# Second layer of a recommendation top with examples on the partitions

**Profiler page.** One profiled execution on the slowest core, in us unless ns is written; L12 is line 12 of the kernel. 1 busy time (PEld: TensorE's weight loads), 2 busy tenths in 40 slices (PEclk: granted clock), 3 DMA queues, 4 the chain that ended last, 5 costly groups with the idle time before them and its releaser, 6 DMA issues.

```text
span 95.6 us, 1178 instructions; the slowest of 8 cores (93.0 to 95.6 us)
## 1 busy us (share of the span) xinstructions
PE 76.9 (80%) x447; PEld 56.6 (59%) x447; DVE 50.7 (53%) x79; ACT 36.5 (38%) x71; POOL 41.0 (43%) x48
## 2 busy tenths in 40 slices
PE   5944990029005999999999999989999999999992
PEld 1234990027001334935888887656568788999980
DVE  5680299864001000237789779999977772000131
ACT  2352000530001010439866689888765542000130
POOL 0530377777777770005679589997200000000000
PEclk9997599855555559999999999999999999999999
DMA  1885098100010000006999900000000000000000
GB/s 39 79 264 192 20 296 336 11 6 4 7 7 14 7 7 3 0 0 206 347 287 373 412 26 0 10 0 0 0 0 0 0 0 7 0 0 0 0 0 0
DMA packets 1719, 7.08 MB, mean 74 GB/s; under 512 B 593, under 2 KB 1074, under 8 KB 1458
## 3 DMA queue, kind: packets, MB, share of 16 engines
q1 hardware_dynamic: 722, 6.25, 19.6%
q10 hardware_dynamic: 288, 0.58, 2.4%
q0 software_dynamic: 704, 0.18, 2.0%
HBM read 7.01 MB, written 0.00 MB: 73 GB/s over the span
## 4 chain that ended last, share of the span: by engine, by line
PE 55%; DVE 15%; POOL 11%; DMA 10%; issue 5%; ACT 2%; SPq 0%
PE x_ps L297 11%; DVE sq_l L637 11%; POOL raw L284 10%; PE x_ps L455 9%; DMA small_sb<-small_tables 7%; PE sum_ps L340 4%; PE tr_ps L403 3%; PE x_ps L361 3%; DVE sq_h L634 3%; PE x_ps L358 3%; DMA raw<-table,ids_sb 2%; PE x_ps L359 2%; PE sum_ps L317 2%; PE x_ps L385 2%; PE tr_ps L317 2%
## 5 line engine op out<-in xcount | busy, mean ns | idle before, releaser
L284 POOL DMA_INDIRECT raw<-table,ids_sb x22 | 21.1, 961 | 14.3 <-issue 5.5
L291 POOL CAST sq_h<-sq 128x512 fp32r<-128x512 f32 x22 | 19.7, 916 | 12.6 <-ACT sq L497 12.2
L637 DVE TENSOR_TENSOR sq_l<-sq,sq_h 128x512 fp32r<-128x512 f32 x24 | 20.6, 908 | 2.0 <-POOL sq_h L291 1.8
L297 PE MATMUL x_ps<-zeros 128*128 128x512 bf16 x44 | 15.4, 503 | 6.9 <-DMA raw<-table,ids_sb 5.7
L497 ACT ACTIVATE sq<-sum_ps 128x512 f32<-128x512 f32 x28 | 16.3, 596 | 6.2 <-PE sum_ps L340 6.0
L297 PEld LDWEIGHTS x_ps<-zeros 128*128 128x128 bf16 x44 | 4.9, 122 | 14.5 <-DMA raw<-table,ids_sb 6.2
L340 PE MATMUL sum_ps<-et,pairs_sb 78*128 78x512 f32 x28 | 11.6, 421 | 0.0
L361 PE MATMUL x_ps<-sq_l,w0h 128*128 128x512 f32 x24 | 10.1, 421 | 0.1
L358 PE MATMUL x_ps<-sq_h,w0h 128*128 128x512 f32 x24 | 9.7, 403 | 0.0
L359 PE MATMUL x_ps<-sq_h,w0l 128*128 128x512 f32 x24 | 9.5, 394 | 0.0
L618 DVE TENSOR_TENSOR emb<-raw,emb 128x272 fp32r<-128x272 f32 (+3 forms) x4 | 1.3, 322 | 14.7 <-ACT emb L486 14.7
(11 more groups left out here) (90 smaller groups left out, 104.1 us busy)
## 6 DMA issues: line engine op xcount, KB each, us to landing
top_in<-top_pack SPq DMA_DIRECT2D x1, 3844.0 KB, 14.6
w_in<-w_pack SPq DMA_DIRECT2D x1, 1500.5 KB, 7.8
small_sb<-small_tables ACTq DMA_DIRECT2D x1, 496.0 KB, 7.4
small_sb<-small_tables SPq DMA_DIRECT2D x1, 480.0 KB, 7.9
raw<-table,ids_sb POOLq DMA_INDIRECT x22, 2.3
small_sb<-small_tables SPq DMA_DIRECT2D x1, 256.0 KB, 7.2
consts_sb<-consts ACTq DMA_DIRECT2D x1, 72.5 KB, 2.5
ids_sb<-ids SPq DMA_DIRECT2D x1, 19.5 KB, 2.2
```

What stands on the lines that cost most here:

```text
L284: nc.gpsimd.indirect_dma_start(raw[:, f, :], None, tables[f - SMALL], bass.IndirectOffsetOnAxis(ids_sb[:, f:f + 1], 0)).then_inc(gathered[ ...
L291: nc.gpsimd.tensor_copy(sq_h[u % RING][:, :], sq[u % RING][:, :]).then_inc(high_pool, 1)
L297: nc.tensor.matmul(x1_ps[2][:, :], zeros[:, 0:P], zeros[:, :], start=True, stop=True)
L637: nc.vector.tensor_tensor(sq_l[u % RING][:, :], sq[u % RING][:, :], sq_h[u % RING][:, :].bitcast(F32), ALU.subtract).then_inc(low_ready, 1)
```

**Timings so far.**

- time, median of 3 runs: 98.79 us
- the profiled execution's own time: 97.72 us
- its span on the slowest core (of 8, 93.0 to 95.6 us): 95.6 us
- PE busy: 76.9 us (80%)
- DVE busy: 50.7 us (53%)
- ACT busy: 36.5 us (38%)
- POOL busy: 41.0 us (43%)
- chain that ended last, by engine: PE 55%, DVE 15%, POOL 11%, DMA 10%

**Computes.**

```python
def _rec(x_emb, W0, W1):
    x, outs = x_emb, []
    for W in (W0, W1):
        inter = (x[:, :, None, :] * x_emb[:, None, :, :]).reshape(B, x.shape[1] * F, D)
        x = jnp.einsum('bid,hi->bhd', inter, W)
        outs.append(x.sum(axis=-1))
    return jnp.concatenate(outs, axis=-1)
z = _rec(e, W0, W1)                          # 256 per example
h = jnp.concatenate([z, dense_ctx], axis=1)  # 272
h = jnp.maximum(h @ W_top1 + b_top1, 0.0)    # 512
h = jnp.maximum(h @ W_top2 + b_top2, 0.0)    # 256
y = h @ W_top3                               # 1
```

**Modification.** The second layer of the top is turned: `h1` becomes the stationary operand and the 256 columns of `wt2` stream, so that `h2` comes out with the 128 examples on the partitions and the 256 features along the columns of one bank. Its bias is a product of a row of ones with the row `b_top2`, issued at the head of the top's products. The two relus, the products with `wt3` and the copy of `y` go; one VectorE instruction takes the maximum with 0, multiplies by `wt3` (now repeated on all 128 partitions) and sums along the columns. The score then is 128 partitions by 1. The packed load grows by 508 columns, and VectorE fills `ones` at the start.

```diff
-for cols in (FIELDS * H, KT1 * HID1, MT1 * HID2, MT2, MT1, MT2, B):
+for cols in (FIELDS * H, KT1 * HID1, MT1 * HID2, HID2, MT1, HID2, B):
...
-        bt2 = top_in[:, TOP_AT[5]:TOP_AT[6]]
+        bt2 = top_in[0:1, TOP_AT[5]:TOP_AT[6]]
...
-        h2 = sb("h2", [P, MT2, B])
-        y = sb("y", [1, B])
+        ones = sb("ones", [1, B])
+        h2 = sb("h2", [B, HID2])
+        y = sb("y", [B, 1])
...
-        h2_ps = sum_ps
-        y_ps = tr_ps[1]
+        h2_ps = tr_ps[1]
...
             sp.wait_ge(y_ready, 1)
-            sp.dma_start(out.rearrange("b o -> o b"), y[:, :]).then_inc(y_stored, 16)
+            sp.dma_start(out, y[:, :]).then_inc(y_stored, 16)
...
             pe.wait_ge(g_out_act, PIECES * ROUNDS - 1)
             pe.wait_ge(g_out_dve, PIECES * ROUNDS - 1)
+            nc.tensor.matmul(h2_ps[0:B, 0:HID2], ones[:, :], bt2, start=True, stop=False)
             for m in range(MT1):
...
                 pe.wait_ge(h1_act if k % 2 == 0 else h1_dve, k // 2 + 1)
-                for m in range(MT2):
-                    mm = nc.tensor.matmul(h2_ps[m][:, 0:B], wt2[:, k, m * P:(m + 1) * P], h1[:, k, :],
-                                          start=(k == 0), stop=(k == MT1 - 1))
-                    if k == MT1 - 1:
-                        mm.then_inc(h2_full, 1)
-            for m in range(MT2):
-                pe.wait_ge(h2_act if m == 0 else h2_dve, 1)
-                mm = nc.tensor.matmul(y_ps[0:1, 0:B], wt3[:, m:m + 1], h2[:, m, :], start=(m == 0),
-                                      stop=(m == MT2 - 1))
-            mm.then_inc(y_full, 1)
+                mm = nc.tensor.matmul(h2_ps[0:B, 0:HID2], h1[:, k, :], wt2[:, k, :], start=False, stop=(k == MT1 - 1))
+            mm.then_inc(h2_full, 1)
...
-            act.wait_ge(h2_full, 1)
-            nc.scalar.activation(h2[:, 0, :], h2_ps[0][:, 0:B], ACT.Relu, bias=bt2[:, 0:1]).then_inc(h2_act, 1)
...
+            nc.vector.memset(ones[:, :], 1.0)
             nc.vector.memset(zeros[:, :], 0.0).then_inc(zeros_ready, 1)
...
-            dve.wait_ge(h2_full, 2)
-            nc.vector.tensor_scalar(h2[:, 1, :], h2_ps[1][:, 0:B], bt2[:, 1:2], 0.0, ALU.add, ALU.max
-                                    ).then_inc(h2_dve, 1)
-            dve.wait_ge(y_full, 1)
-            nc.vector.tensor_copy(y[:, :], y_ps[0:1, 0:B]).then_inc(y_ready, 1)
+            dve.wait_ge(h2_full, 1)
+            nc.vector.scalar_tensor_tensor(h2[:, :], h2_ps[0:B, 0:HID2], 0.0, wt3, ALU.max, ALU.mult, accum_out=y[:, :]
+                                           ).then_inc(y_ready, 1)
...
-           a["W_top3"].reshape(MT2, P).T, a["b_top1"].reshape(MT1, P).T, a["b_top2"].reshape(MT2, P).T]
+           np.broadcast_to(a["W_top3"].T, (P, HID2)), a["b_top1"].reshape(MT1, P).T, _padded(a["b_top2"][None, :])]
```

More of the change, by code:

```diff
@@ L74 @@
 JOIN = FE
-KT1, MT1, MT2 = 3, HID1 // P, HID2 // P
+KT1, MT1 = 3, HID1 // P
 WARM_UPS = (8, 16, 9, 1, 3, 2)
@@ L224, in cin_tower @@
         h2_full = sem("h2_full")
-        h2_act = sem("h2_act")
-        h2_dve = sem("h2_dve")
-        y_full = sem("y_full")
         y_ready = sem("y_ready")
```

**Predicted.** The prediction took the change to act on a serial tail, where each step after the second layer waits for the one before. Its terms, -0.6 + 0.45 + 0.3, about +0.1 us, gave 98.9 us, between 97.9 and 99.8.

**Effect.** New time over old: 1.0498, so slower.

The changed kernel takes 102.82 us against 98.33 us before (medians; before this comparison the kernel before had run three times, with a median of 98.79 us, and here it has a fourth). Over the executions that are compared the ratio is 1.0498 (95% interval 1.04 to 1.0596), so it is slower by about 5%. The profiled execution took 104.93 us with a span of 102.8 us on its slowest core. On that core alone, core 2, the 78 products of L453 ran at a mean granted clock of 0.84 and took 10.6 us in place of 9.0 us. The clock stood at 1.00 (2.4 GHz) until 80.3 us and from 83.8 us on, and at 0.50 (1.2 GHz) in between. TensorE was busy for 1.49 of the 1.60 us before these products; core 3 was as busy there and kept 1.00, and why core 2 fell is open.

The account below looks back on a forecast made before the run.

Parts of the forecast that it names:

- One VectorE pass in place of two relus, the last products and a copy: From the end of the second layer's products to the finished score: 0.5 us in place of 1.11 us, 0.6 us less.
- The second layer as long as before: In the top: 8 records of 256 columns in place of 16 of 128, so its 2.05 us stay.
- The bias product, a row of ones times the row `b_top2`, fully on the path: Behind the dense products: two records of 256 columns, about 0.45 us, not hidden, moving everything behind by its full length.
- The larger load harmless: The larger load of weights lands long before it is used; no time was added for it.
- The store 0.3 us longer: At the end: one piece of 512 bytes becomes 128 pieces of 4 bytes; 0.3 us more allowed on 1.5 us.
- the load of the ids: A load in 128 pieces that took 2.2 us, cited for allowing the store 0.3 us more.
- the +0.1 us of the forecast: The sum over the changed stretches, -0.6 + 0.45 + 0.3, about +0.1 us: 98.9 us, no change.
- The strongest way to end slower: Scattered store well over the ids' load, some 2 us more, about 100.9 us; slower by over 2% had chance 0.06.

**Why the prediction was wrong.**

The main cause of the 5% is the store of the score. The change turned it from one piece of 512 bytes into 128 pieces of 4 bytes next to each other in HBM, and the time from its issue to the end of the span went from 1.5 us to 7.4 us (medians over the eight cores), with every engine idle. The kernel before with nothing but this store turned took 104.8 us against 98.58 us. What makes it long is that the pieces are neighbours: with 64 bytes from the start of one to the next, in a scratch tensor in HBM, the same store ended 1.8 us after its issue.

Point by point:

- **One VectorE pass in place of two relus, the last products and a copy: -0.6 us foreseen, right.** From the start of the VectorE work to the store's issue it took 0.46 us after 1.13 us, a gain of 0.67 us. The pass took 0.42 us over 128x256, and reading out the sum 0.08 us.
- **The second layer as long as before, right.** 8 records of 256 columns took 1.99 us, 16 of 128 took 2.05 us.
- **The bias product, a row of ones times the row `b_top2`, fully on the path, 0.45 us foreseen, right.** It starts when the last-but-one piece of `g_sb` is out and pushes all that follows by 0.43 us. The rate that the prediction names gives a little more: two records of 256 columns are a quarter of the 2.05 us, 0.51 us.
- **The larger load harmless, right.** It lands in 15.5 us in place of 14.6 us, and TensorE begins the bias product 0.14 us after the copy of `g_sb` that it waits for.
- **The store 0.3 us longer: this is the step that failed.** The prediction took the load of the ids, 128 pieces of 156 bytes in 2.2 us, for a measure of a store in 128 pieces. The store measured 5.9 us more, not 0.3. Nor does 0.3 follow from that load: 2.2 us against the store's 1.5 us is 0.7 us. The estimate priced pieces by their number alone, and neither their number nor their size is the cost by itself; what it left out is where they land. With the last transfer of the changed kernel turned elsewhere, 128 pieces of 4 bytes landed in 1.7 us in SBUF and in 1.4 us in HBM when 64 or 512 bytes lay between their starts. Next to each other in 512 bytes they took 6.2 to 7.5 us in the output, and 7.6 to 16.7 us in a scratch tensor on another chip. 32 neighbouring pieces in the output took 3.2 to 3.3 us. For pieces that are not neighbours the 0.3 us comes out, by luck, since no row gave it: with 64 bytes between starts the time from issue to the end of the span was 1.8 us against 1.5 us, and the whole stretch from the top's first product on took 16.5 us against 16.4 us, the +0.1 us of the forecast.
- **The strongest way to end slower was the right one, and too small.** The prediction named the scattered store as the risk with 2 us, 100.9 us in all, and gave it little weight.

The terms close. -0.67 + 0.43 - 0.06 (from the second layer's start to the VectorE pass) + 5.9 is +5.6 us for the stretch from the top's first product to the end. That stretch is 16.4 us before and 22.0 us after (medians over the cores), also +5.6 us. The time rose by 4.5 us (medians; 4.9 us by the ratio), about 1 us less. Where the difference lies is open. In the two profiled executions the cores reached the top at 77.1 us after the change and at 78.0 us before it (medians), and the cores of one execution differ by over 2.5 us at that point, so it may lie ahead of the change; but these two took 104.93 and 97.72 us and are not the ones whose times differ by 4.5 us, and nothing was tried.

What the waiting is can be placed, but not opened. On core 3 all 144 packets of the store (the row had 2) pass within 1.2 us of the issue, and the report comes five microseconds later, with no work on the DMA engines. As the same pieces were reported after 1.7 us with SBUF as their target, the delay hangs on the target, and in HBM on where the pieces land; that the writes themselves finish late is inferred from this. The Trainium skill, "DMA: Bandwidth & Descriptors", section "Anatomy of one DMA — SWDGE (gpsimd) path", says of another kind of queue that a transfer's semaphore waits until the write is confirmed in the target memory, and that this can be surprisingly long for HBM. This trace agrees, on a hardware queue: 6.3 us to landing on a core whose packets had all passed after 1.2 us.

That neighbours are slow is shown by the spacing. How the memory does it is not. The Trainium skill, same page, section "Specifications", says that transfers below 512 bytes become a read-modify-write. By itself this doesn't explain the loss, since pieces of 4 bytes with 64 bytes from one to the next landed in 1.4 us; that pieces which change the same few bytes must wait for one another's read and write is argued here and not shown. No run changed the spacing below 64 bytes.

As for the rest of the change, the changed kernel with the score turned back to a row by one more product and copy had its store wait at 0.8 us again, but 1.21 us from the VectorE pass to the issue. The product and the copy that turn the score take more than the 0.67 us that the pass had gained: the stretch from the top's first product to the end is 16.9 us, 0.5 us longer than before the change. Its one time, 97.88 us, is not told apart from the 98.58 us of the kernel before.

**What to carry to other kernels.**

When a result moves from a row to a column, with one number on each partition, price its store by where the pieces land. A few bytes from each of 128 partitions into neighbouring addresses of HBM cost some 6 us here, all of it after the last instruction, where nothing hides it. Look at the time from issue to landing of the last transfer, and at whether its packets or its report come late. A load with as many pieces said nothing about it here: that of the ids took 2.2 us.

**What the runs showed of the hardware.**

- 128 writes of 4 bytes to HBM landed in 1.4 us with 64 or 512 bytes between their starts, and in 6.2 to 7.5 us packed in the output. From the issue to the end of the span that is 1.8 us with spaced pieces and 7.4 us with packed ones; as one row the whole score needs 1.5 us.
- The price grows with the number of packed pieces, 3.3 us for 32 and a median of 7.0 us for 128, but not in proportion.
- In a scratch tensor, in one execution on another chip, the same packed pieces took 7.6 to 8.8 us on cores 0, 3, 5 and 6, and 14.4 to 16.7 us on cores 1, 2, 4 and 7. Why some cores pay double is open.
- The 78 products of the second interaction layer took 9.0 us at a granted clock of 1.00 on most cores, and 10.6 us at a mean of 0.84 on five of the 56 cores in the seven traces with the bias product ahead of them. On the 16 cores of the two traces without it none was slow, which is too few to say that the bias product has a part in it.
